# A fused conv, MoE, attention and MoE kernel: woven router steps two units apart, y's second half behind the block's end, late normalising on VectorE, products without a reader

## The chip, the cores and the metric

One Trainium2 chip, one NeuronCore. The metric is device microseconds for one execution of the whole program.

## The reference

Four layers over x of shape (8, 24, 24, 128), 4608 tokens of 128 channels, all in float32; each adds to x. The change lies between the end of the first and the end of the second.

```python
x = x + L0_conv(ln_c(x))      # q, k, v of 16 channels; y = sigmoid(q) * num / den; y @ out_w + out_b
t = t + L0_ffn(ln_t(t))       # shared expert + 8 experts, the two best by softmax(x @ router)
x = x + L1_conv(ln_c(x))      # attention per image, 576 tokens
t = t + L1_ffn(ln_t(t))       # 16 experts with a capacity
# L0_ffn
shared_out = silu(x @ shared_gate) * (x @ shared_up) @ shared_down
probs = softmax(x @ router)                       # 8 experts
combine = the two largest of probs per token, else 0
y = (silu(x @ W_gate[e]) * (x @ W_up[e])) @ W_down[e]
out = shared_out + sum over e of combine[:, e] * y[e]
```

## The kernel before

The program is written engine by engine, with semaphores between the engines; each engine runs its queue in order. Tokens are handled in 12 chunks of 384 (three tiles of 128). R holds the residual stream, three tiles of a chunk beside each other.

The second block (line 397) ends the first layer. TensorE mixes k and kv per half of the batch (lines 471 to 473), VectorE makes y of each half by a product, a reciprocal and a product (lines 421 to 425), and SyncE and ScalarE lay it out by token with three DMAs each per half (lines 459 and 442) into ytok, 33 rows of which are used: 16 of y, and one of ones for the bias. ScalarE also rounds the expert weights once (line 447). All engines meet at the block's end.

The third block (line 1344) runs front_gpsimd, front_vector, front_scalar and front_tensor first. project_out(n) multiplies ytok by wo (line 722) into the bank OUT_AT[n]; residual3(n) adds it to R (line 618), stats3(n) takes the statistics (line 626) and, behind every third chunk, the moments (lines 144 to 154); rstd3 on GpSimd takes the power (line 160). The router needs the normalised tokens turned: for the chunks 0 to 5 (FRONT) ScalarE (normalised3, line 688) or VectorE (apply, line 645) normalises, TensorE turns (turned3, line 740), ScalarE copies twice (copies3, lines 696 and 697), VectorE subtracts the rounded copy for the low half (low_halves3, line 633), and TensorE makes the logits (logits3, line 749). choose and weigh (lines 536 to 563) pick two experts per token for half of all tokens at once. The weights are turned (line 716), copied, stored to DRAM and spread back over the partitions (lines 584 and 574).

The expert loop then has 60 units: per chunk the shared expert (unit 0 of five) and four pairs of experts. In unit u TensorE makes two products of three passes each (feed, lines 915 to 917) and the down product of unit u - 3 (line 943), ScalarE takes silu (line 1052), GpSimd multiplies it by the router weights (line 862), VectorE multiplies gate and up (hidden, lines 1100 and 1104). feed(u) waits for the product of unit u - 2 on VectorE; if unit u - 2 is the shared one, also for that of unit u - 1. The steps of the router for chunks 6 to 11 are woven into the units by tables: turned at units 5, 6, 7, 10, 11, 12, logits one unit later, normalised by ScalarE one unit ahead, the second half chosen in units 14 to 18 and its weights turned in units 19 to 23. Layers three and four follow the loop.

Of the kernel before, what the change touches and what calls it, by code (L numbers as in the profile page):

```python
# [36 lines left out]
P = 128  # L37
# [45 lines left out]
def metaformer_kernel(nc, A, out):  # L83
    ctx = ExitStack()
    with ctx:
# [34 lines left out]
        ytok = wide2[0:33, :].bitcast(F32)  # L120
# [52 lines left out]
        wo = sb("wo", [33, C])  # L173
# [15 lines left out]
        nmr3 = [sb(f"nmr3_{g}", [P, GT]) for g in range(NG)]  # L189
# [187 lines left out]
        mt = lsb("mt", [TD, 4, CH])  # L377
# [15 lines left out]


        var3, rs3, dve3, nm3 = (sem(n) for n in "var3 rs3 dve3 nm3".split())
        xna, xnd, ld3 = sem("xna"), sem("xnd"), late_sem("ld3")
        with nc.Block() as block:
            @block.vector
            def _(dve):
# [18 lines left out]
                for h in range(2):  # L418
                    m = mt[:, 2 * h:2 * h + 2]
                    dve.wait_ge(qTs, h + 1)  # L420
                    d.did(nc.vector.tensor_tensor(m[:, 1], bank[3 * h][:TD, :CH], m[:, 0], ALU.mult))
                    d.wait()
                    d.did(nc.vector.reciprocal(m[:, 0], m[:, 1]))
                    d.wait()
                    nc.vector.tensor_tensor(y[h], bank[3 * h + 1][:TD, :CH], m[:, 0], ALU.mult).then_inc(y_ok, 1)

            @block.scalar
            def _(act):
# [9 lines left out]
                for h in range(2):  # L438
                    act.wait_ge(y_ok, h + 1)
                    for t in range(1, T96, 2):  # L440
                        to = ytok[0:HID, :].rearrange("d (b t n) -> d b t n", b=B, t=T96)
                        act.dma_start(to[:, 4 * h:4 * h + 4, t, :],
                                      y[h][t * HID:(t + 1) * HID, :].rearrange("d (b n) -> d b n", b=4)
                                      ).then_inc(y_in[h], 16)
                    if h == 0:
                        act.wait_ge(lds, 16)
                        nc.scalar.activation(gu_w[0][:], wstage[:], ACT.Copy).then_inc(split_h, 1)

            @block.sync
            def _(sp):  # L450
# [3 lines left out]
                for h in range(2):  # L454
                    sp.wait_ge(y_ok, h + 1)
                    for t in range(0, T96, 2):

                        to = ytok[0:HID, :].rearrange("d (b t n) -> d b t n", b=B, t=T96)
                        sp.dma_start(to[:, 4 * h:4 * h + 4, t, :],
                                     y[h][t * HID:(t + 1) * HID, :].rearrange("d (b n) -> d b n", b=4)  # L460
                                     ).then_inc(y_in[h], 16)
# [141 lines left out]
        def front_gpsimd(pool):  # L603
# [8 lines left out]
            for h in range(2):  # L612
                pool.wait_ge(y_in[h], 16 * T96)
# [1640 lines left out]
```

## Time and profile before

| | us |
|---|---|
| median of three runs | 432.52 (431.04 to 433.4) |
| the profiled execution | 431.77, span 430.0 |
| TensorE busy | 354.8 (83% of the span) |
| VectorE busy | 280.3 |
| ScalarE busy | 156.9 |
| GpSimd busy | 172.3 |
| mean granted TensorE clock | 0.899 of full |

PE is TensorE, PEld its weight loads, DVE VectorE, ACT ScalarE, POOL GpSimd, SP SyncE; SPq and ACTq are their queues of DMA issues. All times below are microseconds from the start of the span. A wait in brackets gives the idle time of the engine and what released it.

### The profile page before, as it was taken

How to read it: one execution, taken by the hardware profiler on the slowest of the kernel's cores; microseconds unless marked ns; L12 is line 12 of the kernel's file. 1: busy time of each engine (PE TensorE's matmuls, PEld its weight loads, DVE VectorE, ACT ScalarE, POOL GpSimd, SP SyncE). 2: the span in 40 equal slices, each digit the busy share in tenths (PEclk: the TensorE clock that was granted, in tenths of full speed). 3: DMA queues.
4: the chain of work that ended last, by engine and by line, in shares of the span. 5: the costliest groups of instructions: out<-in, count | busy, mean ns of one | idle time of the engine just before them, and what ended most of it. 6: DMA issues, size and time to landing. Idle time of an engine off the chain costs nothing.

```text
span 430.0 us, 6367 instructions
## 1 busy us (share of the span) xinstructions
PE 354.8 (83%) x2077; PEld 296.5 (69%) x2077; DVE 280.3 (65%) x892; ACT 156.9 (36%) x340; POOL 172.3 (40%) x189
## 2 busy tenths in 40 slices
PE   5965569976788899999978999998898873999880
PEld 5955559755566578887858999997798741983430
DVE  4946666762317557758665767765766687359997
ACT  2121154344445242443354445764653620330000
POOL 6740130053136375466412580101055664006873
PEclk9999555698989899999995999999999788799996
DMA  8950296251303332356001111001000012961335
GB/s 183 256 163 2 63 423 252 80 121 28 73 2 73 75 80 75 77 135 134 6 3 27 35 37 36 16 21 36 0 32 27 31 44 68 316 227 50 104 94 152
DMA packets 29502, 39.29 MB, mean 91 GB/s; under 512 B 4544, under 2 KB 24833, under 8 KB 29206
## 3 DMA queue, kind: packets, MB, share of 16 engines
q1 hardware_dynamic: 24958, 32.05, 27.2%
q0 software_dynamic: 1728, 3.54, 2.7%
q10 hardware_dynamic: 2784, 3.29, 2.2%
q8 instruction: 17, 0.28, 0.3%
q14 instruction: 15, 0.12, 0.1%
HBM read 22.92 MB, written 12.93 MB: 83 GB/s over the span
## 4 chain that ended last, share of the span: by engine, by line
PE 53%; DVE 10%; POOL 9%; ACT 7%; issue 6%; DMA 3%; POOLq 0%; SPq 0%; DVEq 0%; ACTq 0%
PE ps L943 7%; PE ps L1986 7%; PE ps L915 4%; POOL xn L1397 4%; PE ps L917 4%; PE ps L916 4%; PE ps L749 3%; PE ps L2135 3%; PE ps L1954 2%; ACT xn L688 2%; PE ps L1966 2%; POOL wide L1397 2%; POOL slots L1365 2%; PE ps L722 2%; PE ps L740 2%
## 5 line engine op out<-in xcount | busy, mean ns | idle before, releaser
L862 POOL TENSOR_TENSOR xe_all<-wide,wstage 128x384 f32<-128x384 f32 x48 | 48.2, 1008 | 86.9 <-ACT wstage L1052 72.8
L1052 ACT ACTIVATE wstage<-ps 128x384 f32<-128x384 f32 (+1 forms) x60 | 29.2, 489 | 82.4 <-PE ps L917 80.0
L1986 PE MATMUL ps<-V,wide 128*128 128x129 f32 x400 | 52.1, 279 | 0.0
L943 PE MATMUL ps<-xe_all,wd 128*128 128x384 f32 x120 | 50.1, 501 | 0.0
L1986 PEld LDWEIGHTS ps<-V,wide 128*128 128x128 f32 x400 | 49.1, 194 | 0.1
L915 PE MATMUL ps<-wide,gu_w 128*128 128x384 f32 x108 | 46.8, 433 | 1.9 <-DVE xe_all L1104 1.8
L1104 DVE TENSOR_TENSOR xe_all<-ps,xe_all 128x384 f32<-128x384 f32 x48 | 26.5, 554 | 31.3 <-POOL xe_all L862 28.4
L160 POOL TENSOR_TENSOR rstd<-sm,neg_half 128x9 f32<-128x9 f32 x10 | 18.1, 1806 | 68.7 <-DVE sm L154 52.1
L2030 PE MATMUL ps<-ew,xTd 128*128 128x512 f32 x72 | 37.4, 656 | 3.6 <-DVE R L1696 3.5
L1696 DVE SCALAR_TENSOR_TENSOR R<-ps,dense_w,R 128x128 f32<-128x128 f32 x144 | 38.3, 342 | 1.2 <-PE ps L2030 1.1
L916 PE MATMUL ps<-wide,gu_w 128*128 128x384 f32 x108 | 38.2, 354 | 0.0
L917 PE MATMUL ps<-wide,gu_w 128*128 128x384 f32 x108 | 38.1, 353 | 0.0
L1798 ACT ACTIVATE wide<-ps 128x576 f32<-128x576 f32 (+1 forms) x40 | 25.9, 648 | 31.7 <-PE ps L1966 31.6
L1365 POOL DMA_INDIRECT slots<-xn,sidx x27 | 26.4, 976 | 26.2 <-DVE sidx L1575 19.0
L1449 DVE TENSOR_REDUCE mx<-ps 128x1 f32<-128x576 f32 (+1 forms) x35 | 26.2, 748 | 13.2 <-PE ps L1954 13.0
L1397 POOL DMA_INDIRECT xn<-slots,gidx x18 | 18.6, 1035 | 33.0 <-DMA slots<-wide 27.8
L915 PEld LDWEIGHTS ps<-wide,gu_w 128*128 128x128 f32 x108 | 21.8, 202 | 7.8 <-DVE xe_all L1104 3.1
L2030 PEld LDWEIGHTS ps<-ew,xTd 128*128 128x128 f32 x72 | 13.5, 202 | 19.3 <-issue 11.1
L633 DVE TENSOR_TENSOR wide<-ps,wide 128x384 fp32r<-128x384 f32 x12 | 6.6, 556 | 26.2 <-ACT wide L697 26.2
L916 PEld LDWEIGHTS ps<-wide,gu_w 128*128 128x128 f32 x108 | 21.7, 201 | 2.6
L943 PEld LDWEIGHTS ps<-xe_all,wd 128*128 128x128 f32 x120 | 22.5, 195 | 0.3
L1954 PE MATMUL ps<-Q,K 97*128 97x288 f32 x70 | 18.6, 348 | 4.3 <-DVE mx L1449 3.6
(271 smaller groups left out, 791.9 us busy)
## 6 DMA issues: line engine op xcount, KB each, us to landing
wide<-combine_w SPq DMA_DIRECT2D x22, 384.0 KB, 4.9
slots<-xe_all SPq DMA_DIRECT2D x7, 768.0 KB, 12.9
xe_all<-slots SPq DMA_DIRECT2D x16, 192.0 KB, 3.9
slots<-wide ACTq DMA_DIRECT2D x16, 192.0 KB, 3.0
xall<-in_x SPq DMA_DIRECT2D x8, 288.0 KB, 7.5
out<-R SPq DMA_DIRECT2D x9, 192.0 KB, 2.1
Q<-sQK SPq DMA_DIRECT2D x8, 144.0 KB, 2.4
K<-sQK SPq DMA_DIRECT2D x8, 144.0 KB, 2.5
```

What stands on the lines that cost most here:

```text
L862: nc.gpsimd.tensor_tensor(t4[v % 2], cB[c % 2][:, of_expert(u), :], s4[u % 2], ALU.mult).then_inc(t_ok, 1)
L915: nc.tensor.matmul(o, gu_w[0][:, w], xTH[:, at], start=True, stop=False)
L916: nc.tensor.matmul(o, gu_w[0][:, w], xTL[:, at], start=False, stop=False)
L917: return nc.tensor.matmul(o, gu_w[1][:, w], xTH[:, at], start=False, stop=True)
L943: nc.tensor.matmul(o, wd[:, of_expert(u), :], h4[q], start=k == 0, stop=k == NB2 - 1).then_inc(dn, 1)
L1052: nc.scalar.activation(s4[u % 2][:r], bank[u % 2][:r, :CH], ACT.Silu).then_inc(s_ok, 1)
L1365: nc.gpsimd.indirect_dma_start(slots, bass.IndirectOffsetOnAxis(sidx[g % 2][:, t:t + 1], 0), xn_buffer(g)[:, t, :], None).then_inc(sc6[g % ...
L1397: nc.gpsimd.indirect_dma_start(fetched[t // GT][:, t % GT, :], None, slots, bass.IndirectOffsetOnAxis(gidx[:, t:t + 1], 0)).then_inc(ga8[t ...
L1696: nc.vector.scalar_tensor_tensor(at, of, weight, at, ALU.mult, ALU.add).then_inc(s9, 1)
L1954: last = nc.tensor.matmul(psum[1][:, h * 512:h * 512 + HALF], K[n % 3][:, i0:i0 + P], Q[n % 3][:, h * HALF:(h + 1) * HALF], start=True, st ...
L1986: last = nc.tensor.matmul(bank[6 + k // 3][:, k % 3 * (C + 1):(k % 3 + 1) * (C + 1)], PT[n % 2][:, jk, i0:i0 + P], V[n % 2][:, jk, :], sta ...
L2030: last = nc.tensor.matmul(bank[b], xTd[:, (t - DENSE0) * P:(t - DENSE0 + 1) * P], ew[:, 4 * quad:4 * quad + 4, :].rearrange("c e f -> c (e ...
```

## The change

In words, by place:

- The second half of y is made by VectorE at the start of the third block instead of the end of the second; its six DMAs follow there, SyncE's ahead of the loads of the later layers, ScalarE's behind the rounding of the expert weights, which has also moved there. GpSimd zeroes its tile behind the second y, since that tile now shares room with y's scratch.
- ytok and wo use all 128 rows (those added are ones times zeros).
- Three products of 512 columns without a reader stand at the end of the second block, three at the start of the third, and two of 384 columns behind each of the front's six turns.
- The front's projections 6 to 8 come ahead of its turns, 9 to 11 behind the first units' products; the weight subtraction comes behind the first residuals, and residuals 6 and 7 among the low halves.
- The chunks 6 to 11 are normalised by VectorE, not ScalarE. Chunk 6 and GpSimd's power for chunks 6 to 8 are done ahead of the loop.
- The woven steps stand at units 2, 4, 6, 11, 13, 15, the logits two units behind the turn, the subtraction two units ahead of the turn in VectorE's queue. The second half is chosen in units 16 to 20, its weights turned in units 22 to 26, and the first of their stores and the spread of chunk 6 go ahead of the others.

```diff
-        ytok = wide2[0:33, :].bitcast(F32)
+        ytok = wide2[:].bitcast(F32)
...
-        wo = sb("wo", [33, C])
+        wo = sb("wo", [P, C])
...
-        mt = lsb("mt", [TD, 4, CH])
+        mt = xe_all[:TD, 2 * CH:6 * CH].rearrange("p (k n) -> p k n", k=4)
...
+        def write_y(dve, d, h):
+            m = mt[:, 2 * h:2 * h + 2]
+            dve.wait_ge(qTs, h + 1)
+            d.did(nc.vector.tensor_tensor(m[:, 1], bank[3 * h][:TD, :CH], m[:, 0], ALU.mult))
+            d.wait()
+            d.did(nc.vector.reciprocal(m[:, 0], m[:, 1]))
+            d.wait()
+            nc.vector.tensor_tensor(y[h], bank[3 * h + 1][:TD, :CH], m[:, 0], ALU.mult).then_inc(y_ok, 1)
+
+        def lay_out_y(eng, h, odd):
+            eng.wait_ge(y_ok, h + 1)
+            for t in range(odd, T96, 2):
+                to = ytok[0:HID, :].rearrange("d (b t n) -> d b t n", b=B, t=T96)
+                eng.dma_start(to[:, 4 * h:4 * h + 4, t, :],
+                              y[h][t * HID:(t + 1) * HID, :].rearrange("d (b n) -> d b n", b=4)
+                              ).then_inc(y_in[h], 16)
...
+                write_y(dve, d, 0)
...
+                lay_out_y(act, 0, 1)
...
+                lay_out_y(sp, 0, 0)
...
+                for _ in range(3):
+                    nc.tensor.matmul(bank[6], ident, konst[:, :512], start=True, stop=True)
...
-        OUT_AT = (6, 7, 0, 1, 6, 7, 6, 7, 4, 5, 6, 7)
+        OUT_AT = (6, 7, 0, 1, 6, 7, 6, 7, 1, 7, 6, 7)
...
+            if g == 0:
...
+            pool.wait_ge(y_ok, 2)
             nc.gpsimd.memset(zrow, 0.0).then_inc(z4, 1)
...
+            rstd3(pool, 2)
...
+        def apply(dve, n):
+
+            g = n // 3
+            dve.wait_ge(rs3, g + 1)
+            if g >= 2:
+                dve.wait_ge(tr3, 3 * (g - 1))
+            for t in tiles3(n):
+                i = t % GT
+                ins = nc.vector.tensor_scalar(xn[g % 2][:, i, :], R[:, t, :], sm[g][:, 4, i:i + 1],
+                                              rstd[g][:, i:i + 1], ALU.subtract, ALU.mult)
+            ins.then_inc(xnd, 1)
...
+            d = Steps(dve, dve2)
+            d.base = steps2[0]
+            write_y(dve, d, 1)
             dve.wait_ge(ldr, 16)
             for n in range(FRONT):
                 residual3(dve, n)
                 if n:
                     stats3(dve, f, n - 1)
             stats3(dve, f, FRONT - 1)
+            dve.wait_ge(split_h, 1)
+            nc.vector.tensor_tensor(gu_w[1][:], wstage[:], gu_w[0][:].bitcast(F32), ALU.subtract).then_inc(wlo, 1)
             low_halves3(dve, 0)
+            residual3(dve, 6)
             low_halves3(dve, 1)
+            stats3(dve, f, 6)
             for n in range(3, FRONT):
-                apply(n)
-            for n in range(2, FRONT):
-                low_halves3(dve, n)
+                apply(dve, n)
+            low_halves3(dve, 2)
+            residual3(dve, 7)
+            low_halves3(dve, 3)
+            stats3(dve, f, 7)
+            low_halves3(dve, 4)
+            low_halves3(dve, 5)
...
-            for n in range(FRONT, FRONT + 3):
-                residual3(dve, n)
-                stats3(dve, f, n)
+            residual3(dve, 8)
+            stats3(dve, f, 8)
+            apply(dve, 6)
             return d
...
+            act.wait_ge(lds, 16)
+            nc.scalar.activation(gu_w[0][:], wstage[:], ACT.Copy).then_inc(split_h, 1)
+            lay_out_y(act, 1, 1)
             normalised3(act, 0)
...
+            for _ in range(3):
+                nc.tensor.matmul(bank[6], ident, konst[:, :512], start=True, stop=True)
...
+            pe.wait_ge(y_in[1], 16 * T96)
+            for n in (6, 7, 8):
+                pe.wait_ge(tok_ok, n - 1 if n < 8 else 4)
+                project_out(pe, n)
             pe.wait_ge(ld2, 16 * LOADS2)
+            pe.wait_ge(split_h, 1)
             for n in range(FRONT):
                 turned3(pe, n)
                 if n:
                     logits3(pe, n - 1)
+                for _ in range(2):
+                    nc.tensor.matmul(bank[0][:, :CH], gu_w[0][:, :P], gu_w[0][:, :CH], start=True, stop=True)
             logits3(pe, FRONT - 1)
-            pe.wait_ge(y_in[1], 16 * T96)
-            pe.wait_ge(tok_ok, FRONT)
-            project_out(pe, 6)
-            project_out(pe, 7)
-            pe.wait_ge(xl3, FRONT - 1)
-            project_out(pe, 8)
...
-        LATE_W = (19, 20, 21, 22, 23)
-        TURN_AT = {5: 6, 6: 7, 7: 8, 10: 9, 11: 10, 12: 11}
-        LOGITS_AT = {u + 1: n for u, n in TURN_AT.items()}
-        NORMAL_AT = {u - 1: n for u, n in TURN_AT.items()}
-        RSTD3_AT = {2: 2, 7: 3}
-        KEEP_AT = {9: 2, 14: 3}
-        CHOOSE_AT = {14: 0, 15: 1, 16: 2, 17: 3}
-        EXP_AT, WEIGH_AT = 15, 18
+        LATE_W = (22, 23, 24, 25, 26)
+        TURN_AT = {2: 6, 4: 7, 6: 8, 11: 9, 13: 10, 15: 11}
+        LOGITS_AT = {u + 2: n for u, n in TURN_AT.items()}
+        COPY_AT = {u - 1: n for u, n in TURN_AT.items()}
+        LOW_AT = {u - 2: n for u, n in TURN_AT.items()}
+        OUT_STEPS = {1: (9, 10), 4: (11,)}
+        RESIDUAL_AT = {1: 9, 3: 10, 5: 11}
+        NORMAL_AT = {0: 7, 2: 8, 8: 9, 10: 10, 12: 11}
+        RSTD3_AT = {7: 3}
+        KEEP_AT = {8: 2, 16: 3}
+        CHOOSE_AT = {16: 0, 17: 1, 18: 2, 19: 3}
+        EXP_AT, WEIGH_AT = 17, 20
...
+                lay_out_y(sp, 1, 0)
...
-                store_weights(sp, EARLY, len(W_TILES), cs[2])
+                store_weights(sp, EARLY, EARLY + 1, cs[2])
                 sp.wait_ge(cs[2], 16)
-                for c in range(CHUNKS // 2, CHUNKS):
+                sp.wait_ge(t_ok, (NB2 - 1) * (CHUNKS // 2 - 1))
+                spread(sp, CHUNKS // 2)
+                store_weights(sp, EARLY + 1, len(W_TILES), cs[2])
+                sp.wait_ge(cs[2], 32)
+                for c in range(CHUNKS // 2 + 1, CHUNKS):
...
-                    if k == 0 and c < 2:
-                        pe.wait_ge(tok_ok, 10 + c)
+                    if k == 0 and c == 1:
+                        pe.wait_ge(tok_ok, 11)
...
-                        pe.wait_ge(xl3, FRONT)
-                        project_out(pe, 9)
-                        for n in (10, 11):
-                            pe.wait_ge(tok_ok, n - 3)
-                            project_out(pe, n)
+                        pe.wait_ge(tok_ok, 9)
+                    for n in OUT_STEPS.get(u, ()):
+                        if n == 11:
+                            pe.wait_ge(tok_ok, 10)
+                        project_out(pe, n)
...
-                    if u in NORMAL_AT:
-                        normalised3(act, NORMAL_AT[u])
-                    if u in TURN_AT:
-                        copies3(act, TURN_AT[u])
+                    if u in COPY_AT:
+                        copies3(act, COPY_AT[u])
                     if u == EXP_AT:
                         exponent3(act, 1, 0)
-                    if u in LATE_W:
-                        weights_copy(act, EARLY + LATE_W.index(u))
+                    if u + 1 in LATE_W:
+                        weights_copy(act, EARLY + LATE_W.index(u + 1))
...
-                    if u in (0, 1, 2):
-                        residual3(dve, 9 + u)
-                        stats3(dve, f3, 9 + u)
-                    if u in TURN_AT:
-                        low_halves3(dve, TURN_AT[u])
+                    if u in LOW_AT:
+                        low_halves3(dve, LOW_AT[u])
+                    if u in NORMAL_AT:
+                        apply(dve, NORMAL_AT[u])
+                    if u in RESIDUAL_AT:
+                        residual3(dve, RESIDUAL_AT[u])
+                        stats3(dve, f3, RESIDUAL_AT[u])
```

## Rows read from the trace of the kernel before

**Rows 1.** Busy time by stretch: length, PE, PEld, DVE, ACT, POOL, clock, DMA, GB/s

```profile
48.00:77.30 29.30, 25.38 (x111) 23.53 (x111) 20.70 (x74) 10.38 (x24) 5.72 (x6) 0.50 0.65 262
77.30:110.80 33.50, 27.16 (x134) 21.26 (x135) 16.79 (x51) 13.39 (x31) 11.87 (x12) 0.85 0.30 73
110.80:131.00 20.20, 15.17 (x76) 11.84 (x75) 6.17 (x14) 9.06 (x23) 5.90 (x7) 0.92 0.18 41
131.00:155.10 24.10, 20.67 (x97) 14.90 (x96) 16.38 (x44) 10.60 (x21) 13.03 (x16) 0.93 0.32 69
155.10:217.50 62.40, 61.73 (x308) 50.98 (x308) 40.77 (x94) 23.25 (x49) 36.49 (x46) 1.00 0.38 86
```

**Rows 2.** Timelines (start, length, line) around the block's end; last, a DMA group

```profile
41.90 2.55 DVE L423 RECIPROCAL mt<-mt 96x384 f32<-96x384 f32 x1
44.48 0.55 DVE L425 TENSOR_TENSOR xe_all<-ps,mt 96x384 f32<-96x384 f32 x1
...
41.43 2.32 ACTq L442 DMA_DIRECT2D wide<-xe_all  x3
45.07 2.14 ACTq L442 DMA_DIRECT2D wide<-xe_all  x3
...
48.09 8.01 PE L722 MATMUL ps<-wo,wide 33*128 33x128 f32 x36 [8.20 <-PEq L397]
...
wide<-xe_all ACTq DMA_DIRECT2D x6, 24.0 KB, 2.1
```

**Rows 3.** Timelines of VectorE and TensorE in the front

```profile
49.81 0.56 DVE L618 TENSOR_TENSOR R<-R,ps 128x384 f32<-128x384 f32 x1 [0.25 <-PE ps L722]
59.37 0.17 DVE L154 TENSOR_SCALAR sm<-sm 128x9 f32<-128x9 f32 x1
...
66.68 0.87 PE L740 MATMUL ps<-konst,xn 128*128 128x128 f32 x3
67.34 1.29 PE L749 MATMUL ps<-rt,xTf 128*128 128x8 f32 x6
...
77.06 0.31 DVE L563 TENSOR_TENSOR weights<-w,col 128x144 f32<-128x144 f32 x1
```

**Rows 4.** Timelines behind the first weighing: spread, projections, second expert product

```profile
80.56 2.46 SPq L574 DMA_DIRECT2D wide<-combine_w  x4
...
81.13 2.27 PE L722 MATMUL ps<-wo,wide 33*128 33x128 f32 x18
...
88.30 1.00 POOL L862 TENSOR_TENSOR xe_all<-wide,wstage 128x384 f32<-128x384 f32 x1 [2.19 <-ACT wstage L1052]
```

**Rows 5.** Timelines of one unit with a woven step

```profile
98.13 0.55 DVE L1104 TENSOR_TENSOR xe_all<-ps,xe_all 128x384 f32<-128x384 f32 x1
...
99.30 0.42 PE L915 MATMUL ps<-wide,gu_w 128*128 128x384 f32 x1
...
100.51 1.25 ACT L688 ACTIVATE xn<-R,nmr,rstd 128x128 f32<-128x128 f32 x3
...
102.55 0.56 DVE L633 TENSOR_TENSOR wide<-ps,wide 128x384 fp32r<-128x384 f32 x1 [3.87 <-ACT wide L697]
103.02 0.55 DVE L1104 TENSOR_TENSOR xe_all<-ps,xe_all 128x384 f32<-128x384 f32 x1
```

**Rows 6.** Timelines where the second half's router weights are ready

```profile
141.10 0.31 DVE L563 TENSOR_TENSOR weights<-w,col 128x144 f32<-128x144 f32 x1
...
141.46 0.83 PE L716 MATMUL ps<-konst,weights 128*8 128x128 f32 x4 [2.72 <-DVE weights L563]
```

**Rows 7.** Timeline of VectorE: normalising with and without a product of GpSimd

```profile
161.66 1.53 DVE L1125 TENSOR_SCALAR xn<-R,sm,rstd 128x128 f32<-128x128 f32 x3
163.58 0.84 DVE L1125 TENSOR_SCALAR xn<-R,sm,rstd 128x128 f32<-128x128 f32 x3
```

**Rows 8.** Busy time in two stretches of one microsecond (columns as in group 1)

```profile
42.00:43.00 1.00, 0.00 (x0) 0.00 (x0) 1.00 (x1) 0.00 (x0) 0.00 (x0) 0.85 0.09 15
104.00:105.00 1.00, 1.00 (x6) 1.00 (x6) 0.00 (x0) 0.00 (x0) 0.00 (x0) 0.57 0.00 0
```

More of the change, by code:

```diff
@@ L188, in metaformer_kernel @@
         xe_all = sb("xe_all", [P, NXE * CH])
-        nmr3 = [sb(f"nmr3_{g}", [P, GT]) for g in range(NG)]
+        nmr3 = sb("nmr3", [P, GT])
         W_QK, W_V = wcol, wcol + C
@@ L417, in _ @@
                                             ALU.mult).then_inc(ekvs, 1)
[L418 to L425, printed above, removed]
+                write_y(dve, d, 0)
+                steps2.append(d.n)
             @block.scalar
@@ L437, in _ @@
                     nc.scalar.activation(mt[:, 2 * h], bank[3 * h + 2][:TD, :CH], ACT.Copy).then_inc(qTs, 1)
[L438 to L447, printed above, removed]
+                lay_out_y(act, 0, 1)
             @block.sync
@@ L453, in _ @@
                 sp.dma_start(rt2[:], A["rt2"]).then_inc(ld2, 16)
[L454 to L461, printed above, removed]
+                lay_out_y(sp, 0, 0)
             @block.tensor
@@ L627, in stats3 @@
             if n % 3 == 2:
-                norm_moments(f, ins, GT, n // 3, P, EPS_T, var3, mean=0.5 if n // 3 == 1 else -0.5)
+                norm_moments(f, ins, GT, n // 3, P, EPS_T, var3, mean=-0.5 if n < 3 else 0.5)
         def low_halves3(dve, n):
@@ L680, in normalised3 @@
         def normalised3(act, n):
-            g = n // 3
-            act.wait_ge(nm3, 1 if g == 0 else g)
-            if g >= 2:
-                act.wait_ge(tr3, 3 * (g - 1))
+            act.wait_ge(nm3, 1)
             for t in tiles3(n):
-                i = t % GT
-                ins = nc.scalar.activation(xn[g % 2][:, i, :], R[:, t, :], ACT.Identity,
-                                           bias=nmr3[g][:, i:i + 1], scale=rstd[g][:, i:i + 1])
+                ins = nc.scalar.activation(xn[0][:, t, :], R[:, t, :], ACT.Identity,
+                                           bias=nmr3[:, t:t + 1], scale=rstd[0][:, t:t + 1])
             ins.then_inc(xna, 1)
@@ L727, in turned3 @@
         def turned3(pe, n):
-            if n // 3 == 1:
+            if n < 3:
+                pe.wait_ge(xna, n + 1)
+            else:
                 pe.wait_ge(xnd, n - 2)
-            else:
-                pe.wait_ge(xna, n + 1 if n < 3 else n - 2)
             if n == 9:
```

14 lines of the change are left out of this document (2 added, 12 removed).

## The prediction

> **What bounds the kernel now.** I read the busy time by stretches first [rows 1]. The stretch edges are marks in VectorE's queue: 77.3 us is the end of the first weighing (line 563), and 110.8, 131.0 and 155.1 are where the products of units 9, 15 and 25 start (lines 1100 and 1104, counted from unit 0). From 155.1 to 217.5 us TensorE is busy 61.73 of 62.4 us: there the expert loop runs at TensorE's pace, and neither the change nor this text moves anything in it or in the 212.5 us behind it; they only start earlier. The stretch from 77.3 to 155.1 is different: it takes 77.8 us, TensorE is busy 63.0, so 14.8 us are holes, and the granted clock is 0.85 to 0.93. Those holes, and half of the cold time, are all that a new order of the woven steps can win there. From 48 to 77.3 the clock is at 0.50 throughout, although TensorE is busy 25.4 of 29.3 us.
>
> Then I read what each hole waits for. Between the blocks [rows 2] the last arrival is ScalarE's issuing of the second half of y (45.07 + 2.14 = 47.21); TensorE starts 0.9 later, at 48.09. In a unit with a router step [rows 5] the chain is visible whole: products at 99.30, ScalarE's normalising at 100.51 (three, 1.25), its two copies, VectorE's subtraction at 102.55, and only then the unit's own product at 103.02, with TensorE's logits waiting for the same subtraction. The product before that one started at 98.13, so the period is 4.9 us where the loop behind 155.1 needs 62.4 / 34.4 = 1.8 per unit. There are six such units, 5 to 7 and 10 to 12. Last, TensorE waits 2.7 for the second half's router weights [rows 6].
>
> **The change, part by part.** I replay the queues in their new order with durations of the rows; times with a plus count from the end of the first weighing, w (77.3 before).
>
> *The block's end.* With y's second half gone, the last arrival is ScalarE's first three DMAs: 41.43 + 2.32 = 43.75, 3.46 earlier. VectorE enters at about 44.5 and first does the half that was moved: 0.55 + 2.55 + 0.55 and two hand-overs, 3.7 as before [rows 2], so its first residual can start at 48.2, not 49.81 [rows 3]. SyncE and ScalarE then issue six DMAs (1.9 and 2.3 us); ahead of SyncE's six loads and seven zero fills they cost these 2 us, and GpSimd's zeroing waits for the second y too, both under the front. Nobody needs the second half before product 6.
>
> *Products without a reader.* Three of 512 columns in each place. One pass of 128 columns took 8.01 / 36 = 0.22 cold, so three products (two passes of four times the columns) take 5.3 cold, 2.7 at full clock. The three in the old block end inside VectorE's first half: free. The three in the new one start at 44.6 and end between 47.3 and 49.9, while y's first half has landed near 45.2 (the third DMA issued about 43.1, 2.1 to landing [rows 2]): they delay the first projection by 2.1 to 4.7, of which VectorE's own 48.2 hides all of the first and half of the second. No row shows which. The nearest: the clock fell near 42.8 with TensorE idle [rows 8]; now its idle time is 2.1, between 42.5 and 44.6; behind a hole of 2.1 in the loop it fell near 104.1 although the products had begun again [rows 8]. VectorE needed 9.7 us for six residuals with statistics, from 49.81 to 59.54 [rows 3], about 1.0 of it waiting for TensorE; 8.7 on, their end becomes 56.9 to 59.8.
>
> *The front's six steps.* Before they stand 2.1 apart on TensorE at the half clock (0.87 for three transposes, 1.29 for the logits [rows 3]). Two added products of the experts' kind (some 0.2 each at full clock, as a unit of 1.8 holds six and two down passes) make that about 2.8 at half clock or 1.4 at full. VectorE gains the weight subtraction (1.62, under the wait for ScalarE), two residuals and two statistics (2.2) there, and loses them behind w. With the full clock VectorE's order sets the end: subtraction 0 at 58.9, 1 at 60.9, three normalisings to 64.5, the last subtraction at 67.6, then logits and choosing (5.2, unchanged): w = 74.1, that is -3.2. At half clock and a late start it is +1.5. I take -1.2, near the middle, because the rows on the clock point both ways.
>
> *From w to unit 9 (33.5 before).* Ahead of unit 0 VectorE does one residual with statistics and moments (2.1), waits for GpSimd's power (1.85) and normalises chunk 6 (0.84): unit 0 at +4.9, as before (+4.7). The weights go through DRAM and back: the second expert product of GpSimd started at 88.30, +11.0 [rows 4], on a spread issued behind 80.56, and stays there. The three projections (2.27 for three [rows 4]) leave the way of unit 1's products, without gain, as the spread comes later. Behind +11: unit 2 at +12.4; its step (turn 7) sends the products of unit 4, projection 11, logits and turn through TensorE, so unit 3 starts at +17.6; unit 4 +19.3; unit 5 behind turn 8 +21.8; unit 6 behind a residual and moments +25.0; unit 8 behind GpSimd's power +28.0; unit 9 at +30.5. That is -3.0. Unit 5 is later than before (+17.5): the steps now come first, the gain only once all three are over.
>
> *Units 9 to 15 (20.2 before).* A step now costs: second half of the products 0.5, down product 0.65, logits 0.66, turn 0.3, copies 0.86, subtraction 0.5, normalising 0.84, the unit's product 0.55: 4.9, the same 4.9 as before, but for two units, the second of which follows 0.6 later. Three steps over six units are 3 x 5.4 = 16.2: -4.0.
>
> *Units 15 to 25 (24.1 before).* Ten units at 1.8 are 18.0; five groups of weight transposes at 0.5 add 2.5; the wait for the weights (141.46, 2.72 [rows 6]) goes, since they are chosen by unit 20 and wanted at 22, and so does the cold stretch behind it. 20.5: -3.6. The second half's spread for chunk 6 is issued some 9 us ahead of its use: no new wait.
>
> *What the replay leaves out.* Hand-overs between engines (0.05 to 0.2 each; about 0.25 per step): +1.5. Holes of 2 us remain ahead of units 7, 12 and 22, with cold products behind them. The stretches from 110.8 and 131.0 hold 3.2 and 3.4 us of half clock (2 x 0.08 x 20.2 and 2 x 0.07 x 24.1 [rows 1]), one such spell each, and a spell costs half of itself, 1.6: +2.5 for one and a half, between 0 and 5.
>
> *Normalising on VectorE.* The rows show that three of these instructions take 0.84 alone and 1.53 under a product of GpSimd [rows 7]; all six of the late chunks colliding would add 6 x 0.7 = 4.2. In the replay GpSimd has finished when VectorE gets to them, but for chunk 7: I take 0.6, inside the 2.5.
>
> Sum: -1.2 - 3.0 - 4.0 - 3.6 + 1.5 + 2.5 = -7.8. The profiled execution took 431.77, so 424.0; the median of the three runs is 432.52, 0.75 more, which I carry: **424.7**.
>
> **The rivals.**
> (a) *The clock comes back.* If the filler products hold the full clock from 44.6 on, w moves by -3.2 and of the 2.5 only 0.5 are due: 431.77 - 3.2 - 10.6 + 1.5 + 0.5 + 0.75 = 420.7, and up to 2 less. For it: behind the transposes of the weights the projections run at 0.13 per pass, not 0.22 [rows 4]. Against: 29.3 us of busy TensorE at 0.50 [rows 1].
> (b) *The fillers do not do what they say*: the front stays at half clock and they only lengthen it. w + 1.5, loop as forecast: 427.4.
> (c) *GpSimd's products hold up the normalisings.* All six collide: 424.7 + 3.6 = 428.3. Each chunk's normalising stands right behind a subtraction and ahead of the next unit's product, so all of it is on the path. The Trainium skill's "GPSIMD Engine Reference" (section Specifications) names the mechanism: the SBUF interfaces of GpSimd are shared with VectorE, with contention for VectorE instructions in a two-port mode or with two SBUF inputs; by that page ScalarE was the better place for this work.
> (d) *No difference.* The loads and fills, issued 2 to 3 us later, are still moving when the first router weights are stored on the same queue, and the loop's holes only shift: w + 1.5 and half of the loop's 6.6 gives 430.7.
> (e) *Slower.* VectorE's subtractions now stand ahead of the next unit's product two units early, and wait there for TensorE, which stands behind the previous unit's product. A pair of units costs 5.4 in my sum, 6.7 before (4.9 + 1.8). If the second unit cannot follow at 0.6, because its GpSimd product was also waiting for the held-up one, the pair costs 4.9 + 0.84 + 2.4 = 8.1: six times 1.4 more than before, less 3.6 of the third stretch and 1.2 of the front: 432.5 + 3.6 = 436. It decides for slower from a pair above 7.5. Against it: two buffers lie between the product of GpSimd and that of VectorE, and ScalarE and GpSimd run on while VectorE waits.
>
> **How the numbers follow.** My forecast (421.5 to 427) 0.43, (a) 0.15, (b) 0.15, (c) 0.08, (d) 0.1, (e) 0.09. The range leaves out (e), the upper end of (d) and the tip of (a): 418.5 to 431. A difference under 0.5% (2.2 us) is about what a measurement of this kernel can't tell from none; so faster 0.81, same 0.1, slower 0.09.
>
> **What would show it.** First projection between 47.3 and 49.9 and the end of the six residuals near 58 (step one); the end of the first weighing near 76 and the clock in the front (two); unit 9 some 31 us, unit 15 some 48 and unit 25 some 70 us behind it; a VectorE wait of 1.5 to 4 ahead of each of the six late subtractions, but at every second unit; no wait of TensorE for the weights ahead of the late transposes; 62 to 63 us from unit 25 to 59 and the same 212.5 behind. I am wrong if unit 9 starts later than +35, if the weighing ends later than 79, or if the loop behind unit 25 gets longer.

## The result and the profile after

Before took 433.29 us in the median of 20 runs (429.33 to 438.52), after 430.44 (426.52 to 432.44): a ratio of 0.9932, interval 0.9905 to 0.9959. The change is faster by 2.9 us, 0.7%, where the prediction said 7.8. The profiled execution took 430.54 (span 428.6, mean clock 0.916).

The marks of the prediction, in both profiles (w is the end of the first weighing, plus counts from w):

| | w | unit 9 | unit 15 | unit 25 | unit 59 | span |
|---|---|---|---|---|---|---|
| before | 77.4 | +33.45 | +53.7 | +77.75 | 217.5 | 430.0 |
| forecast | 76.1 | +30.5 | +46.7 | +67.2, with allowances +71.2 | | |
| after | 78.7 | +33.3 | +52.55 | +73.95 | 215.4 | 428.6 |

So the front lost 1.4 where 1.2 were to be gained, the way to unit 9 gained 0.1 instead of 3.0, units 9 to 15 gained 1.0 instead of 4.0, units 15 to 25 2.7 of 3.6. The same five stretches as in [rows 1], now in the busy time by stretch of the kernel after (length, PE, PEld, DVE, ACT, POOL, clock, DMA, GB/s):

```profile
48.00:78.70 30.70, 22.37 (x125) 19.48 (x123) 23.12 (x83) 10.38 (x24) 6.92 (x5) 0.72 0.64 254
78.70:112.10 33.40, 27.03 (x134) 21.67 (x135) 18.27 (x57) 10.06 (x22) 11.58 (x10) 0.83 0.30 74
112.10:131.30 19.20, 15.16 (x73) 11.97 (x71) 7.46 (x18) 6.21 (x14) 6.39 (x8) 0.91 0.35 81
131.30:152.70 21.40, 17.63 (x93) 13.87 (x94) 15.75 (x47) 9.65 (x18) 12.65 (x16) 1.00 0.17 40
152.70:215.40 62.70, 62.58 (x315) 51.55 (x313) 40.03 (x94) 24.42 (x52) 36.49 (x46) 1.00 0.37 87
```

The second line is nearly that of before: as long, with as many holes (idle time of TensorE) and no warmer. The third is 1.0 shorter, all of it hole. Only the fourth has changed much: the clock there is 1.00 instead of 0.93, and TensorE waits no more for the second half's weights [rows 6].

What holds the second stretch is in VectorE's timeline of the kernel after (start, length, line, in brackets the idle time before and its releaser):

```profile
87.75 0.56 DVE L634 TENSOR_TENSOR wide<-ps,wide 128x384 fp32r<-128x384 f32 x1 [3.31 <-ACT wide L709]
88.22 1.54 DVE L650 TENSOR_SCALAR xn<-R,sm,rstd 128x128 f32<-128x128 f32 x3
89.69 0.55 DVE L1127 TENSOR_TENSOR xe_all<-ps,xe_all 128x384 f32<-128x384 f32 x1
...
91.32 0.54 DVE L1127 TENSOR_TENSOR xe_all<-ps,xe_all 128x384 f32<-128x384 f32 x1
97.47 0.56 DVE L634 TENSOR_TENSOR wide<-ps,wide 128x384 fp32r<-128x384 f32 x1 [5.61 <-ACT wide L709]
97.95 0.85 DVE L650 TENSOR_SCALAR xn<-R,sm,rstd 128x128 f32<-128x128 f32 x3
98.71 0.55 DVE L1127 TENSOR_TENSOR xe_all<-ps,xe_all 128x384 f32<-128x384 f32 x1
```

and in TensorE's, at the same time:

```profile
86.32 0.49 PE L755 MATMUL ps<-konst,xn 128*128 128x128 f32 x3
...
86.99 0.34 PE L944 MATMUL ps<-wide,gu_w 128*128 128x384 f32 x1
90.29 0.69 PE L942 MATMUL ps<-wide,gu_w 128*128 128x384 f32 x1 [2.96 <-DVE xe_all L1127]
...
93.93 0.34 PE L944 MATMUL ps<-wide,gu_w 128*128 128x384 f32 x1
94.10 0.81 PE L970 MATMUL ps<-xe_all,wd 128*128 128x384 f32 x2
94.75 0.83 PE L737 MATMUL ps<-wo,wide 128*128 128x128 f32 x6
95.41 0.73 PE L764 MATMUL ps<-rt,sH 128*128 128x8 f32 x6
96.00 0.53 PE L755 MATMUL ps<-konst,xn 128*128 128x128 f32 x3
```

Unit 2's product on VectorE was done at 91.86. The next in VectorE's queue is the subtraction of the step that TensorE turns only at 96.00, behind the rest of unit 3's products, those of unit 4, two down products, a projection and the logits; the copies follow, and VectorE stands 5.6 us with unit 3's product queued behind. Ahead of that, unit 1's product at 89.69 came behind a wait of 3.3 and a normalising of 1.54, and TensorE, which may go no further than two units ahead, waited 2.96 for it. All six subtractions:

```profile
DVE wide L634 <- ACT wide L709: 22.3, 6, 5.6
```

(from the waits between 83 and 155 us: total, count, longest.) Before it was 20.3, also in six waits: the change moved that idle time and did not remove it.

The front, in TensorE's timeline and then VectorE's:

```profile
44.82 4.51 PE L771 MATMUL ps<-konst 128*128 128x512 f32 x6 [2.34 <-PEq L416]
49.16 4.18 PE L737 MATMUL ps<-wo,wide 128*128 128x128 f32 x36
```

```profile
47.99 0.55 DVE L404 TENSOR_TENSOR xe_all<-ps,xe_all 96x384 f32<-96x384 f32 x1
50.10 1.16 DVE L619 TENSOR_TENSOR R<-R,ps 128x384 f32<-128x384 f32 x2 [1.56 <-PE ps L737]
```

VectorE is ready at 48.54, near the 48.2 that were forecast, but the three products without a reader (six passes) end at 49.3, and the first residual starts at 50.10. The clock, full from 60 to 66, is at 0.51 from 66 to 79, although two further products follow each turn there.

### The profile page after: what moved, and what is told of

Read it like the earlier page. It is cut to its first block, busy times and chain, and to the rows that moved or that the text cites. A ratio compares the mean times of both kernels' runs of the same rounds, so it can differ in the third digit from the quotient of the medians.

```text
span 428.6 us, 6414 instructions
## 1 busy us (share of the span) xinstructions
PE 356.5 (83%) x2101; PEld 296.5 (69%) x2101; DVE 283.0 (66%) x910; ACT 150.7 (35%) x322; POOL 173.8 (41%) x187
## 4 chain that ended last, share of the span: by engine, by line
PE 55%; DVE 11%; POOL 9%; ACT 6%; issue 5%; DMA 3%; POOLq 0%; SPq 0%; DVEq 0%; ACTq 0%
PE ps L970 9%; PE ps L2011 8%; PE ps L942 5%; POOL xn L1422 4%; PE ps L943 4%; PE ps L944 4%; PE ps L2160 3%; PE ps L1979 2%; PE ps L1991 2%; POOL wide L1422 2%; POOL slots L1390 2%; PE ps L737 2%; PE ps L764 2%; PE ps L731 1%; PE ps L2172 1%
## 5 line engine op out<-in xcount | busy, mean ns | idle before, releaser
L942 PE MATMUL ps<-wide,gu_w 128*128 128x384 f32 x108 | 47.3, 438 | 12.9 <-DVE xe_all L1123 7.3
L2011 PE MATMUL ps<-V,wide 128*128 128x129 f32 x400 | 54.1, 286 | 0.0
L160 POOL TENSOR_TENSOR rstd<-sm,neg_half 128x9 f32<-128x9 f32 x10 | 19.4, 1936 | 85.3 <-DVE sm L154 69.8
L2011 PEld LDWEIGHTS ps<-V,wide 128*128 128x128 f32 x400 | 51.2, 201 | 0.1
L1474 DVE TENSOR_REDUCE mx<-ps 128x1 f32<-128x576 f32 (+1 forms) x35 | 26.2, 749 | 12.8 <-PE ps L1979 12.6
```

Of the source, the lines that this page charges most:

```text
L942: nc.tensor.matmul(o, gu_w[0][:, w], xTH[:, at], start=True, stop=False)
L2011: last = nc.tensor.matmul(bank[6 + k // 3][:, k % 3 * (C + 1):(k % 3 + 1) * (C + 1)], PT[n % 2][:, jk, i0:i0 + P], V[n % 2][:, jk, :], sta ...
```

## The experiments

Each run is an edit of the kernel after; the ratios are against the kernel before, measured on the same chip beside it. That kernel took 433.6 us in the median beside e1 to e4, 433.4 beside e5 to e8 and 431.2 beside e9 to e12, so for the last four the difference of the medians flatters the run by some 2 us, and the ratio is the better guide. The marks come from each run's profiled execution. Behind unit 25 all the kernels run nearly the same instructions, and yet that part took 272.2 to 277.1 us in these executions: a difference of that size there says nothing of an edit.

| run | us | ratio (interval) | w | unit 9 | unit 25 |
|---|---|---|---|---|---|
| after | 430.44 | 0.9932 (0.9905 to 0.9959) | 78.7 | +33.3 | +73.95 |
| e1_one_unit_apart | 424.56 | 0.9807 (0.9753 to 0.9862) | 78.7 | +29.4 | +68.4 |
| e2_loop_fill | 424.62 | 0.9792 (0.9745 to 0.9839) | 79.5 | +31.8 | +70.7 |
| e3_act_norm | 431.43 | 0.9959 (0.9927 to 0.9991) | 78.7 | +35.7 | +78.0 |
| e4_no_front_fill | 424.95 | 0.9845 (0.979 to 0.990) | 75.1 | +33.8 | +74.35 |
| e5_one_apart_no_fill | 421.19 | 0.9705 (0.9635 to 0.9776) | 75.3 | +30.25 | +70.9 |
| e6_no_block_fill | 428.17 | 0.9881 (0.9831 to 0.9931) | 77.3 | | +75.15 |
| e7_no_step_fill | 428.28 | 0.9893 (0.9852 to 0.9933) | 75.4 | | +76.1 |
| e8_low_own_unit | 412.49 | 0.9535 (0.9486 to 0.9583) | 78.4 | +26.4 | +59.8 |
| e9_low_one_ahead | 419.65 | 0.9749 (0.9691 to 0.9807) | 77.2 | +27.1 | +63.6 |
| e10_low_only | 412.46 | 0.9566 (0.9515 to 0.9617) | 77.7 | +25.6 | +58.55 |
| e11_low_own_no_fill | 410.85 | 0.9530 (0.9482 to 0.9579) | 75.8 | | +59.35 |
| e12_y_back | 413.88 | 0.9591 (0.9538 to 0.9644) | 77.5 | | +61.0 |

The theory that I began with: the new order of the steps is what it seemed, its gain is eaten by cold spells behind the remaining holes, and the products without a reader delay the front. The first rival: rival (e) of the prediction, the subtractions two units ahead in VectorE's queue hold up the units. The second: rival (c), normalising on VectorE.

### Steps one unit apart again

```diff
-        TURN_AT = {2: 6, 4: 7, 6: 8, 11: 9, 13: 10, 15: 11}
-        LOGITS_AT = {u + 2: n for u, n in TURN_AT.items()}
-        COPY_AT = {u - 1: n for u, n in TURN_AT.items()}
-        LOW_AT = {u - 2: n for u, n in TURN_AT.items()}
-        NORMAL_AT = {0: 7, 2: 8, 8: 9, 10: 10, 12: 11}
+        TURN_AT = {5: 6, 6: 7, 7: 8, 10: 9, 11: 10, 12: 11}
+        LOGITS_AT = {u + 1: n for u, n in TURN_AT.items()}
+        COPY_AT = {u: n for u, n in TURN_AT.items()}
+        LOW_AT = {u: n for u, n in TURN_AT.items()}
+        NORMAL_AT = {5: 7, 6: 8, 9: 9, 10: 10, 11: 11}
```

KEEP_AT, CHOOSE_AT, LATE_W, EXP_AT and WEIGH_AT also go back to those of before.

> The changed kernel with only the tables of the woven steps put back: turns at units 5, 6, 7, 10, 11, 12, logits one unit later, copies and subtraction at the turn's own unit, second half chosen at 14 to 18 and turned at 19 to 23. If the spacing itself is what the loop gained (first weighing to unit 25: 77.8 us before, 73.9 in the changed kernel), this takes about 4 us longer than the changed kernel, 434 us, and the stretch is back at 77 to 78. Rival (the spacing gains nothing, the 4 us come from the projections and GpSimd's power that left the loop): within 1 us of the changed kernel, 430, and the stretch stays near 74.

Measured: 424.56, 5.9 below after, and the loop to unit 25 shorter by 5.55 with an equal w. It came out the other way from what I had written for either theory: the old places of the steps beat the new ones once the chunks are normalised ahead. The run changes several things at once, above all the distance of the steps and the subtraction's place in VectorE's queue (its waits ahead of subtractions are 9.0, not 22.3), so it does not say which; e8 does.

### Products without a reader in the loop's holes

```diff
+        def fill(pe, count, u):
...
+            for _ in range(count):
+                nc.tensor.matmul(bank[6 if u == 7 else 5][:, CH:512], ident, konst[:, :P], start=True, stop=True)
...
+                    fill(pe, {3: 7}.get(u, 0), u)
...
+                        fill(pe, {7: 6, 12: 6}.get(u, 0), u)
```

> The changed kernel plus products without a reader in the three longest holes of TensorE in the loop: seven of 128 columns behind the first product of unit 3, six ahead of unit 7, six ahead of unit 12. Theory of the cold spells (the three falls of the clock at 90.5, 103.9 and 117.7 us ate the gain): the clock stays at full through units 3 to 14, each spell of 3.3 us gives back up to 1.6, first weighing to unit 15 goes from 52.6 to 48 to 50 us and the time falls by 3 to 5 us to about 426.5. Rival (VectorE and ScalarE hold the chain, TensorE has slack there): the clock stays up too, but the time moves by less than 1 us.

Measured: 424.62, 5.8 below after. (The profiled execution took 429.14, as its part behind unit 25 was the longest of all, 277.1, so I use its stretches up to there.) The busy time by stretch of the kernel after, over the three holes and what lies between them:

```profile
90.00:94.00 4.00, 3.71 (x11) 3.11 (x12) 1.83 (x6) 0.22 (x1) 1.01 (x1) 0.57 0.75 184
94.00:103.00 9.00, 6.61 (x41) 5.26 (x39) 3.74 (x11) 2.87 (x7) 2.01 (x2) 1.00 0.41 87
103.00:108.00 5.00, 4.06 (x13) 3.56 (x14) 4.71 (x15) 0.56 (x2) 2.00 (x2) 0.66 0.00 0
...
116.50:121.00 4.50, 3.81 (x11) 3.23 (x12) 2.33 (x6) 0.49 (x1) 1.63 (x2) 0.62 0.08 13
```

and of this run in the same places:

```profile
91.00:95.00 4.00, 3.88 (x22) 3.35 (x23) 1.66 (x6) 0.49 (x1) 2.01 (x2) 1.00 0.71 154
...
103.00:108.00 5.00, 3.68 (x16) 2.90 (x17) 3.96 (x14) 1.36 (x3) 2.72 (x2) 1.00 0.01 3
...
115.60:121.00 5.40, 4.70 (x27) 4.19 (x28) 2.35 (x6) 1.08 (x3) 2.72 (x4) 1.00 0.07 13
```

After has three cold stretches, behind TensorE's waits of 2.96, 2.24 and 2.23; with 19 small products there the clock stays at 1.00. So cold spells are real: 3.25 in the profile to unit 25; what else the median gained is not explained. VectorE's two longest waits, 5.61 and 5.46, are 4.11 and 3.82 here. But the loop is still at +70.7, and e8 to e10 show that the order costs more.

### The late chunks normalised by ScalarE

```diff
+                    if u in NORMAL_AT:
+                        normalised3(act, NORMAL_AT[u])
...
-                    if u in NORMAL_AT:
-                        apply(dve, NORMAL_AT[u])
```

> The changed kernel with the chunks 6 to 11 normalised by ScalarE again, at the units of the changed kernel. Theory of contention (three of five normalisings in the loop took 1.54, 1.64 and 2.04 us on VectorE under a product of GpSimd, 0.84 else, and all stand ahead of a unit's product): 2 to 5 us less than the changed kernel, about 427. Rival (ScalarE's 1.25 per chunk lands in the same chain, as in the kernel before): no less than the changed kernel, 430 to 432.

Measured: 431.43, and unit 25 at +78.0, 4.05 later than after. VectorE's instructions did collide (1.54, 0.85, 1.64, 0.84 and 2.04 in the loop of after, 2.7 over five times 0.84 in all), so the mechanism of rival (c) is there. But on ScalarE it gains nothing: VectorE's waits ahead of the six subtractions grow from 22.3 to 28.9, as the normalising now stands in the queue whose copies the subtraction waits for. By the time alone the two cannot be told apart (0.9959, interval 0.9927 to 0.9991, against 0.9932).

### The products without a reader taken out

e4 takes out all of the front's, e6 those of 512 columns, e7 those of 384.

```diff
-                for _ in range(3):
-                    nc.tensor.matmul(bank[6], ident, konst[:, :512], start=True, stop=True)
...
-            for _ in range(3):
-                nc.tensor.matmul(bank[6], ident, konst[:, :512], start=True, stop=True)
...
-                for _ in range(2):
-                    nc.tensor.matmul(bank[0][:, :CH], gu_w[0][:, :P], gu_w[0][:, :CH], start=True, stop=True)
```

> The changed kernel without the three groups of products without a reader ahead of the loop (six of 512 columns, twelve of 384). Theory that they pay: the front runs at half clock as before, the first weighing ends 1 to 3 us later than 78.7 and the time is 431.5 to 433. Rival (they delay more than they warm: the first projection began at 49.2 although y's first half had landed near 45.5, and the clock fell at 66.5 all the same): the first projection begins near 46, the first weighing ends at 77 to 78.5 and the time is 429 to 430.5.

> The changed kernel without the six products of 512 columns around the block's end; those behind the turns stay. If the products at the block's start delay the front (first projection at 49.2, 45.3 without any): projection at 45.3, first weighing at 75 to 76.5, about 426. Rival (the products behind the turns are what costs): weighing stays at 78 or later, 430.

> The changed kernel without the two products of 384 columns behind each of the front's turns; the six around the block's end stay. If the products around the block's end are the cost, the weighing stays near 77.5 to 78.7 and the time at 429 to 430; if those behind the turns are (0.6 to 1.0 each pair, six pairs): weighing at 75 to 76, about 426.

Measured: 424.95, 428.17 and 428.28; 5.5, 2.3 and 2.2 below after, and e4 faster than either of its expectations. TensorE's timeline of e4, and then its busy time by stretch:

```profile
45.31 6.21 PE L735 MATMUL ps<-wo,wide 128*128 128x128 f32 x36 [5.42 <-DMA wide<-xe_all]
```

```profile
45.00:52.00 7.00, 6.21 (x36) 6.05 (x36) 6.90 (x17) 0.93 (x1) 1.79 (x2) 0.69 0.14 25
52.00:60.00 8.00, 4.79 (x32) 3.90 (x33) 7.00 (x28) 4.75 (x13) 5.13 (x3) 0.98 0.88 272
60.00:75.00 15.00, 10.05 (x45) 9.13 (x43) 11.66 (x41) 5.61 (x12) 0.00 (x0) 0.50 0.87 364
```

The first projection now waits for y alone and starts at 45.31, the first residual at 48.22, where the prediction had put VectorE, and w is 75.08. The clock needs no products without a reader to rise: behind the projections over 128 rows it is at 0.98 from 52 to 60, where before stood at 0.50 with 33 rows [rows 1, 2]. In e4 it falls from 60 on; with the extra products it stays full until 66, but each pair that follows at half clock takes 0.99 us on TensorE, and w comes 3.6 later. They lengthen the front by more than that clock gives back. Why the clock falls in the last steps of the front in all these runs was not tried.

Which of them cost can be read from w: 75.4 without those behind the turns (e7), 77.3 without those around the block's end (e6), 75.1 without any. So it is mostly those behind the turns, each of which makes its step longer. What the three at the block's start cost differs from run to run with the clock. In the kernel after they took 4.51 us; in e7:

```profile
44.82 2.81 PE L771 MATMUL ps<-konst 128*128 128x512 f32 x6 [1.98 <-PEq L416]
47.47 4.18 PE L737 MATMUL ps<-wo,wide 128*128 128x128 f32 x36
```

There the clock from 45 to 52 was 1.00, not 0.76, and the first residual started at 48.47. Of the seven kernels with all of these products, e9 and e10 too had the full clock there, and w at 77.2 and 77.7; in the other five it fell, and w was 78.4 to 79.5. So even where the products keep the clock at the block's end, w is no earlier than 77.2.

Up to unit 25 the profiles put the price at 3.3 (152.7 in after, 149.4 in e4); the rest of the 5.5 lies behind it, inside the spread there.

### One unit apart, without products without a reader

e1's and e4's edits together.

> The changed kernel with the step tables of the kernel before and without the front's products without a reader. If the two costs found alone (first weighing to unit 25: 73.9 us in the changed kernel, 68.4 with steps one unit apart; first weighing at 78.7 with the products, 75.1 without) are independent they add: weighing at 75, unit 25 some 68.5 behind it, and 420 to 421 us, 9 below the changed kernel. Rival (the clock links them: without the products the loop begins cold and loses 1.5 to 3): 422.5 to 424.

Measured: 421.19, 3.4 below e1 and 3.8 below e4: the two add up in part (5.9 and 5.5 alone). w is 75.3, but unit 25 comes 2.5 later behind it than in e1, with a clock of 0.88 instead of 0.93 up to unit 9 and 0.93 instead of 1.00 from unit 15 to 25. That is what the rival said of a cold loop; e11 below doesn't repeat it.

### The subtraction's place in VectorE's queue

e8 puts copies and subtraction at the turn's own unit, e10 the subtraction alone, e9 the subtraction one unit ahead. Everything else is as after: steps two units apart, extra products in.

```diff
-        COPY_AT = {u - 1: n for u, n in TURN_AT.items()}
-        LOW_AT = {u - 2: n for u, n in TURN_AT.items()}
+        COPY_AT = {u: n for u, n in TURN_AT.items()}
+        LOW_AT = {u: n for u, n in TURN_AT.items()}
```

> The changed kernel with turns still at units 2, 4, 6, 11, 13, 15 and logits two units later, but the copies and VectorE's subtraction at the turn's own unit, as before, not two units ahead of it in VectorE's queue. Theory (VectorE waits for a turn two units ahead, so the product of the next unit, and with it TensorE, stands behind the wait): unit 5 comes 17 to 20 us behind the first weighing instead of 24.5, unit 25 at 68 to 70.5 instead of 73.9, about 425. Rival (it is the positions, with the first turns at units 2, 4 and 6 where the router weights are not yet back from DRAM): unit 5 stays beyond 22, unit 25 at 73 to 74, 430.

> The changed kernel with VectorE's subtraction one unit ahead of the turn's unit in its queue instead of two; copies, turns and logits as in the changed kernel. Theory (what costs is the unit product queued behind the wait): unit 25 between 62 and 70 us behind the first weighing (two ahead 73.9, own unit 59.8), 415 to 425. Rival (it was ScalarE's early copies, which stand ahead of the next silu): unit 25 stays at 73 to 74, 430.

> The changed kernel with VectorE's subtraction at the turn's own unit, but ScalarE's copies still one unit early, ahead of the next silu. If VectorE's place alone is the cause: unit 25 at 59 to 62 behind the first weighing, 412 to 414, as with both moved. If the copies matter too: in between, 418 to 426.

Measured: two units ahead (after) 430.44, one ahead (e9) 419.65, own unit (e10) 412.46; unit 25 at +73.95, +63.6, +58.55; VectorE's waits ahead of the six subtractions 22.3, 10.0, 0.9 us. Time, mark and wait fall together, with one table changed: from two units ahead to none it is 18.0 us by the medians, 15.9 by the ratios. The copies' place makes no difference that these runs can tell (412.49 with, 412.46 without; 0.9535 and 0.9566, with intervals that overlap). e8 was far better than either of its expectations. The waits of e9, then those of e10 (total, count, longest):

```profile
DVE wide L634 <- ACT wide L709: 10.0, 6, 2.9
```

```profile
DVE wide L634 <- ACT wide L709: 0.9, 1, 0.9
```

The sum of the waits is not itself the price: in e8 it is 5.3, in four waits, and the time is that of e10. What counts, by the timelines, is the work that stands behind the wait.

VectorE's timeline of e8, where 87.75 to 98.71 stood above:

```profile
86.41 0.56 DVE L1127 TENSOR_TENSOR xe_all<-ps,xe_all 128x384 f32<-128x384 f32 x1 [1.50 <-POOL xe_all L884]
...
90.08 0.56 DVE L1127 TENSOR_TENSOR xe_all<-ps,xe_all 128x384 f32<-128x384 f32 x1 [1.94 <-POOL xe_all L884]
90.56 0.55 DVE L634 TENSOR_TENSOR wide<-ps,wide 128x384 fp32r<-128x384 f32 x1
91.02 1.47 DVE L650 TENSOR_SCALAR xn<-R,sm,rstd 128x128 f32<-128x128 f32 x3
92.41 0.55 DVE L1127 TENSOR_TENSOR xe_all<-ps,xe_all 128x384 f32<-128x384 f32 x1
```

The subtraction at 90.56 waits for nothing: units 1 and 2 have gone by at 86.41 and 90.08, and the copies came in that time. The loop's stretches of e8, from w to units 9, 15 and 25:

```profile
78.40:104.90 26.50, 24.13 (x135) 19.14 (x136) 17.99 (x57) 9.89 (x22) 11.61 (x10) 0.92 0.40 93
104.90:115.20 10.30, 10.30 (x58) 8.60 (x56) 7.17 (x16) 4.84 (x11) 5.98 (x7) 1.00 0.31 77
115.20:138.20 23.00, 19.92 (x108) 15.88 (x109) 16.21 (x47) 10.90 (x21) 13.15 (x16) 1.00 0.30 70
```

Units 9 to 15 take 10.3 instead of 19.2 us and TensorE has no hole in them: 1.7 per unit, no slower than the loop behind unit 25 (1.8), with two steps inside. The third now falls behind unit 15 (its subtraction is at 117.98), and units 15 to 25 take 23.0 instead of 21.4. From unit 9 to 25 it is 33.4 with all three steps and the late transposes, against 40.6 in after. A collision with GpSimd is still there (1.47 at 91.02).

e8 and e1 both have copies and subtraction at the turn's own unit, and differ in where the steps stand and when the second half is chosen: 412.49 with steps two units apart, 424.56 with the places of before, 12.1 us. So the new spacing does pay, once the subtraction no longer waits ahead of its turn.

### The best of both, and y's second half put back

e11 is e8 without the front's products without a reader. e12 is e11 with y's second half, its DMAs and the rounding of the weights back in the second block.

```diff
+                write_y(dve, d, 1)
...
+                lay_out_y(act, 1, 1)
...
+                lay_out_y(sp, 1, 0)
...
-            write_y(dve, d, 1)
```

> Copies and subtraction at the turn's own unit, and no products without a reader ahead of the loop. If the two costs add: first weighing at 75 instead of 78.4, loop as with the tables alone, 407 to 409.5. Rival (the loop needs the clock that those products bring): 410.5 to 413.

> As the run before it, and y's second half made and laid out ahead of the old block's end again, with the rounding of the expert weights. The part was worth 1.6 us at VectorE's first residual in the sum (48.2 for 49.8): without it 1 to 2.5 us more than that run, 409 to 411.5, and the first weighing at 76 to 77.5. Rival (it is hidden, as the front's end is set by ScalarE and TensorE): within 0.7 us of that run.

Measured: 410.85 and 413.88. e11 beats both kernels, the one after by 19.6 us by the medians and by 17.4 by the ratios. By its time it lies in its rival's range, but not for the rival's reason: its loop is no slower than that of e8 (+59.35 against +59.8). The extra products cost only 1.6 here by the medians (412.49 against 410.85) and 0.2 by the ratios, less than the 5.5 above; up to unit 25 it is 3.1, near the 3.3 of e4, and in the profiles the part behind takes it back (272.9 in e8, 276.5 in e11).

y's second half behind the block's end, with the rounding, is worth 3.0 us by the medians, above either expectation of e12, and 2.6 by the ratios, whose intervals overlap. 1.7 of it is seen at w (75.8 against 77.5), next to the 1.6 of the sum. The other 1.7 up to unit 25 lies between units 15 and 25, where the clock was 0.93 in e12 and 1.00 in e11; nothing shows that y's place did that.

e12 also sets the 128 rows beside the 33 of the kernel before with the least around them changed: its block's end is the old one, and the same projections start at the same time. Before they were at 48.09 and took 8.01 [rows 2]; here, with the busy time from 48 to 56:

```profile
48.13 5.93 PE L736 MATMUL ps<-wo,wide 128*128 128x128 f32 x36 [8.83 <-PEq L416]
```

```profile
48.00:56.00 8.00, 5.96 (x37) 5.83 (x37) 5.35 (x23) 0.00 (x0) 2.42 (x4) 0.77 0.71 209
```

The clock rises in the midst of them. The front as a whole does not end sooner for it: with the 128 rows and the new order of the front, but without the rest, w is 77.5, with 77.4 before.

## Why the prediction was right or wrong

**The block's end** went as forecast: VectorE was ready for its first residual at 48.54 (48.2 forecast), and e12 shows that the place of y's second half is worth about what the sum had, 1.7 at w for 1.6; what took it back in the kernel after stood next to it.

**Products without a reader** is the first step that failed. The prediction put the first projection at 47.3 to 49.9 and w at -1.2. It came at 49.16, inside that range at its late end (the same products left it at 47.3 in e9), the residuals' moments ended at 58.74, inside 56.9 to 59.8, but w was +1.4 (0.35 of it already lost ahead of the block's end): the front at half clock from 66 us on, its steps 2.6 apart. This is rival (b), which had it at +1.5, and e4 and e7 show that the products themselves make it, those behind the turns above all: without any w is 75.08, 2.3 below before. The size of a step with them at half clock was near (2.6, where 2.8 was forecast). What failed is the -1.2 itself, taken near the middle between -3.2 at full clock and +1.5 at half clock and a late start: three of the six steps ran at half clock, and where the first projection was early (e9, e10) w still was 77.2 and 77.7. The prediction gave the 128 rows of the projections no price at all, though the clock rose behind them (0.98, e4); in e12, which has them and the new order of the front but not the rest, w is as before (77.5), so by themselves they did not decide it. The miss of 6.6 in the profiled execution (430.54 against 424.0) is 2.6 in the front, 2.75 from w to unit 25, 1.0 behind that, which is inside the spread there, and 0.2 outside the span.

**From w to unit 9** and **Units 9 to 15** are the steps that failed most. The term "4.9, but for two units, the second of which follows 0.6 later", 5.4 a pair, was mis-sized. Up to unit 2 the replay held (+12.6, 12.4 forecast). Unit 3 came at +20.0 instead of +17.6 and unit 5 at +24.5 instead of +21.8, and the 2.8 that are missing at unit 9 are these. The pairs of units in the trace (unit 1 to 3, 3 to 5, 9 to 11, 11 to 13, 13 to 15) took 9.0, 4.5, 6.25, 8.5 and 4.5; the last three are 19.2, where 16.2 was forecast. The replay let the second unit follow because its data lay ready, and took VectorE's wait as 1.5 to 4; it was 1.75 to 5.6. Rival (e) named the mechanism, the subtraction that holds the next unit's product, and e9 and e10 show it, with one table changed. Part of the longest waits is the cold clock (1.5 and 1.6 of them in e2). The price of rival (e) was not reached: the long pairs exceed its 7.5, but they alternate with short ones, 6.5 in the mean, so the time did not become slower. Its argument against, that two buffers lie between GpSimd's and VectorE's product, did not help, since the wait of VectorE holds TensorE too (2.96 at 90.29).

More than that: I took the order of the change as given and asked what a step costs in it. With the subtraction at its turn's own unit the steps nearly fit into the loop's own pace (33.4 for units 9 to 25 in e8, where sixteen units at 1.84 are 29.5). The two units that the change puts between the steps then do what they can, 12.1 us (e8 against e1); before, the normalising stood in the chain of [rows 5].

**The spells**, +2.5 for one and a half, were three, and e2 gives back 3.25 in the profile to unit 25 and 5.8 in the median.

**Units 15 to 25** were nearly right: 21.4 against 20.5, without a wait for weights ahead of the late transposes. **Behind unit 25**, 62.7 us to unit 59 lies in the forecast 62 to 63; the 213.2 behind that are 0.7 more than before, inside the spread of the runs there.

**Normalising on VectorE** collided in three of five chunks, +2.7, not 0.6. The Trainium skill's "GPSIMD Engine Reference" (section Specifications) tells of interfaces shared by GpSimd and VectorE, and the trace fits it: 1.54 to 2.04 against 0.84. That ScalarE would be the better place, as rival (c) took from it, e3 does not bear out for this order: 4.05 later at unit 25, and no faster.

## What to carry to other kernels

On an engine that runs its queue in order, a woven step's wait belongs behind the work that is ready sooner: put it where its input has arrived, not early; here two units were worth 16 to 18 us. When a replay has a wait on one engine's queue, follow it round the loop to the engine that feeds it before saying that the next unit follows at once. Products that are to hold the clock paid where they filled a known hole (e2) and cost where TensorE's work was on the path (e4, e7), so price each place by itself.

## What the runs showed of the hardware

36 passes of projections over 33 rows left the granted clock at 0.50 while TensorE worked on them without a hole for 8.01 us [rows 1, 2]. The same 36 over 128 rows took 5.93 us from the same start, and the clock was 0.77 from 48 to 56 (e12); in e4 they took 6.21, and the clock was 0.98 in the 8 us that follow. The rows are the likeliest cause, as the edit changes nothing else in these products between before and e12, but they were not varied alone. In the loop, waits of 2.2 to 3.0 us were each followed by a stretch mostly at half clock (0.57, 0.66 and 0.62 above), and with 6 or 7 products of 128 columns in them the clock did not fall. At the block's end, behind holes of 1.1 to 2.1 us (e7, e9, e10) it was 1.00 from 45 to 52, behind 2.2 to 2.7 (after, e1, e2, e3, e8) 0.76 in these runs.
